# Patch embedding of a vision layer: fp32 products of K=96 replaced by three fp16 terms of K=128

## The chip, the cores and the metric

The kernel runs on one core of a Trainium2 chip. The metric is the time of one execution on the device, in microseconds; a kernel's time is the median of its runs. A profile of one execution more shows where the time lies.

## The reference: what is computed

64 images of 3 x 224 x 224 pass through three stages, all in fp32 (heads H = 12, width 192, 8 experts).

```python
h = einsum('bnd,hd->bnh', patchify(x, 16), W) + b      # 196 tokens of 768 pixels per image
xn = layernorm(layernorm(h)) * ln_w
Q = xn * W_qk                                          # per head
attn = softmax(causal(Q @ Q.T / sqrt(192)))
out = attn @ (xn - mean(wte, axis=0)) / position
h = h + concat_heads(out) @ W_o.T
probs = softmax(layernorm(h) @ gate_w.T)               # top 2 of 8 experts, each with a capacity
h = h + weighted sum over the two experts of (t + W2(silu(W1 z) * W3 z))   # t the normed token, z its second norm
```

The change concerns the first line alone: each token is the product of its 768 pixels (three channels, 16 rows, 16 columns) with a matrix of 192 x 768.

## The kernel before

**Stages.** A start loads and turns the weights and sums the 50257 rows of `wte` on DVE (28 portions, L931). Then comes the attention stage, one step per image, and at last the expert stage, 64 chunks of 490 slots. The change touches the start and the attention stage.

**Steps.** `over_steps` (L319) runs the same function `step` on every engine, from At(-1, 1) to two steps after the last image. Two steps form the body of a loop of 29 turns; the first three and the last six are written out. A step has 12 slots, one per head, and several images are in flight in it: its tokens are computed in slots 5 to 11 of the step two before its own and in slots 0 to 3 of the next one, its first norm follows in slots 4 to 7, its second norm, its gate and its scatter to the experts' slots (`BUF`) come in the two steps after its own. Each engine works through its own list in order; between engines there are semaphores only.

**One slot.** For head h, ACT and DVE make the fp16 high and low parts of Q (`high_l` L809, `low_l` L979 and L982, both of these with two operands in SBUF), PE makes the scores (L582), DVE the maximum (L968), ACT the exponentials (L828), POOL scales them (`P`, L1260, two slots later), PE transposes them (`turn`, L590, four slots later), ACT and DVE split them into high and low (L816, L990). In even slots PE sums over V for two heads (`sum_v`, L603 to L613), from which ACT and DVE make OT (L834, L836, L1149, L1152), and in odd slots it projects (L626).

**POOL in a step.** Beside P: the powers for the first norm in slot 6 (L1280 to L1286), for the second in slot 7 (L1267 to L1274), in slot 8 a copy of xn (L1289, on which PE's transposes L653 in slot 9 wait) and V32 (L1291), in slot 9 the copies to V, in slot 10 the scatter of 196 rows to BUF by four indirect DMAs (L1319).

**Tokens.** `load_x` (L353) brings an image to `X` by 6 transfers, after the image before has been aligned. In `X`, 96 partitions hold three groups of 32 image rows; `align` (L777, on ACT, nine copies, slots 3 to 11) brings the 8-pixel runs of each patch to `xtok`, fp32, two buffers. `tok` (L555) multiplies: for each half of an image 8 products of K=96, spread over the slots by `TOK_SLOTS` and `TOK_STEPS`. The result stands in `pACC`; DVE adds the bias in slot 4 (L1051). L1017, the sum of projection and tokens of the image before, runs once per step, in slot 6.

**SP's queue.** In each step `load_x` of the image three ahead comes first; in the steps -1, 0 and 1 then follow 22, 22 and 20 stores of empty slots to BUF (`empty_slots`, L416); at last the store of `hout`, which waits for DVE. In slot 11 of step 1 POOL waits until all 64 stores of empty slots have landed, ahead of its first scatter.

## Time and profile before

| | us |
|---|---|
| median of 3 runs without a profile | 3954.23 (3953.89 to 3974.33) |
| the profiled execution | 3993.67 |
| its span from the first to the last instruction | 3991.8 |
| start, until the tokens of image 0 begin | 0 to 189.67 |
| attention stage | to about 2930 |
| expert stage | from there on |

Busy shares of the span: PE 89%, DVE 74%, ACT 68%, POOL 56%. The span holds the work of the queues between the first and the last instruction; the time of the profiled execution has some 2 us around it. The views used below: the chain that ended last (followed back from the last instruction, each step to what released it), the timeline of an engine (start, length, idle time before it and what ended that), the windows (busy time per engine in a stretch, with the granted clock of TensorE as a share of 2.4 GHz), and the queue of SP. A busy PE counts overlapping, pipelined instructions; how far two starts lie apart says more than a length.

### The profile page before, as it was taken

To read this page: it belongs to the slowest core of one execution; us is meant where nothing else is said; L and a number is where in the kernel's file an instruction comes from. 1 tells how busy PE (TensorE), PEld (TensorE's weight loads), DVE (VectorE), ACT (ScalarE), POOL (GpSimd) and SP (SyncE) were. 2 spreads that over 40 slices of the span, in tenths; PEclk is the share of its full clock that TensorE was granted. 3 is DMA by queue.
4 is the path that set the end of the run, shared out by engine and by line. 5 is a ranking of instruction groups with operands and counts; after the bars stand their busy time and mean duration, and the time that the engine had idled before them with its cause. 6 is when DMAs were issued, how large, how long until landed. Compare 5 with 4: busy or idle time off the path is not lost.

```text
span 3991.8 us, 113926 instructions
## 1 busy us (share of the span) xinstructions
PE 3544.0 (89%) x34868; PEld 3031.0 (76%) x34868; DVE 2963.2 (74%) x10928; ACT 2710.0 (68%) x8224; POOL 2224.6 (56%) x4063
## 2 busy tenths in 40 slices
PE   2289999999999999999999999999979999999994
PEld 1188888888888888888888888889856666666663
DVE  6879989898888888888888889889944444444431
ACT  1188888788788788788788778788735545555552
POOL 0046656555556556556556556556646656566664
PEclk9999999999999999999999999999989999999997
DMA  7871211211211211211111211111023333333335
GB/s 231 274 240 35 51 35 37 49 35 36 49 35 39 46 35 36 49 35 41 45 35 38 47 35 43 42 35 39 11 49 60 62 59 60 58 63 60 59 55 122
...
## 3 DMA queue, kind: packets, MB, share of 16 engines
...
q14 instruction: 181, 1.48, 0.1%
...
## 4 chain that ended last, share of the span: by engine, by line
PE 35%; DVE 28%; issue 19%; POOL 11%; ACT 3%; SPq 1%; DVEq 1%; DMA 1%; POOLq 1%; ACTq 0%
PE banks L626 7%; POOL SUM L1347 7%; PE banks L582 6%; DVE PT L990 4%; PE banks L564 4%; PE banks L518 4%; DVE L L982 3%; PE banks L721 3%; DVE banks L968 3%; PE banks L590 3%; DVE L L979 3%; PE banks L610 2%; PE banks L603 2%; DVE OT L1152 2%; DVE wpart L931 2%
## 5 line engine op out<-in xcount | busy, mean ns | idle before, releaser
L1260 POOL TENSOR_SCALAR P<-P,rinv,nreg 98x98 f32<-98x98 f32 (+1 forms) x1536 | 795.6, 527 | 846.6 <-DVE rinv L1007 841.2
L1347 POOL DMA_INDIRECT SUM<-stream,desti x320 | 523.6, 1636 | 352.5 <-issue 337.7
L626 PE MATMUL banks<-wo,OT 128*98 128x192 f16 x6912 | 655.8, 251 | 26.6 <-DVE OT L1152 25.5
L828 ACT ACTIVATE P<-banks,nm 98x98 f32<-98x98 f32 (+1 forms) x1536 | 570.4, 377 | 143.7 <-DVE nm L968 140.5
L582 PE MATMUL banks<-XT,L 128*98 128x98 f16 (+1 forms) x7680 | 655.5, 234 | 1.7 <-DVE L L982 1.7
L626 PEld LDWEIGHTS banks<-wo,OT 128*98 128x98 f16 x6912 | 600.3, 127 | 49.6 <-DVE OT L1152 46.3
L809 ACT ACTIVATE L<-xT,q 128x196 f16<-128x196 f32 x1536 | 617.7, 452 | 9.3
L518 PE MATMUL banks<-zT,w13t 128*128 128x490 f16 x2560 | 574.9, 372 | 19.9 <-DVE w2t L953 11.5
L564 PE MATMUL banks<-wtok,X 96*98 96x192 f32 x2048 | 551.6, 379 | 0.7 <-DVE hbuf L1051 0.7
L582 PEld LDWEIGHTS banks<-XT,L 128*98 128x98 f16 x7680 | 540.1, 130 | 3.3 <-DVE L L982 2.3
L1172 DVE TENSOR_TENSOR raw<-banks,raw 128x490 f32<-128x490 f32 x256 | 171.1, 668 | 483.3 <-ACT raw L869 477.1
L816 ACT ACTIVATE PT<-banks 98x294 f16<-98x294 f32 x768 | 310.9, 405 | 246.9 <-PE banks L590 246.5
L968 DVE CUSTOM_DVE_ANT_0 banks<-banks,mask 98x98 f32<-98x98 f32 (+1 forms) x1536 | 437.2, 324 | 4.4 <-issue 0.7
L518 PEld LDWEIGHTS banks<-zT,w13t 128*128 128x128 f16 x2560 | 240.4, 97 | 258.6 <-issue 15.9
L564 PEld LDWEIGHTS banks<-wtok,X 96*98 96x98 f32 x2048 | 431.3, 274 | 1.7 <-issue 1.0
L990 DVE TENSOR_TENSOR PT<-banks,PT 98x294 f16<-98x294 f32 x768 | 356.9, 465 | 90.3 <-ACT PT L816 67.8
L789 ACT ACTIVATE X<-X 32x560 f32<-32x560 f32 (+1 forms) x576 | 367.0, 637 | 80.2 <-PE banks L564 61.3
L590 PE MATMUL banks<-id,P 98*98 98x98 f32 x2304 | 335.5, 255 | 86.8 <-issue 41.2
L982 DVE SCALAR_TENSOR_TENSOR L<-xT,q,L 64x196 f16<-64x196 f32 x768 | 398.3, 519 | 11.1
L979 DVE SCALAR_TENSOR_TENSOR L<-xT,q,L 128x196 f16<-128x196 f32 x768 | 366.2, 477 | 44.6 <-ACT L L809 44.3
L721 PE MATMUL banks<-w2t,X 128*98 128x192 f16 x3840 | 338.3, 247 | 52.9 <-ACT stream L908 51.7
L721 PEld LDWEIGHTS banks<-w2t,X 128*98 128x98 f16 x3840 | 322.0, 124 | 76.5 <-ACT stream L908 62.5
...
## 6 DMA issues: line engine op xcount, KB each, us to landing
X<-x SPq DMA_DIRECT2D x384, 189.0 KB, 3.9
...
```

The source lines that it names most:

```text
L518: mm = pe.matmul(o, w13t[:, pe_, w, col:col + 128], zT[:, pc, z, :], start=(n == 0), stop=(n == 4))
L564: mm = pe.matmul(pACC[0:R, half * E:half * E + E], xtok[:, at.par, R * half:R * half + R, q], wtok[:, q, :], start=(q == 0), stop=(q == 7))
L582: mm = pe.matmul(o, Lh[:, lp, s], XT[:, at.par, part, ab, 0:cols], start=(n == 0), stop=(n == 4))
L626: mm = pe.matmul(o, OT[:, p, op, k, R * half:R * half + R], wo[:, wp, 3 * q + k, :], start=(q == 0 and half == 0 and k == 0 and (op, wp) = ...
L721: mm = pe.matmul(o, act[:, pc, ap, k, R * m:R * m + R], w2t[:, pe_, wp, k, :], start=(n == 0 and k == 0 and ap == 0 and wp == 0), stop=(k ...
L809: sc.activation(L[:, h % 3, k, :], xT[:, at.par, ab, :], ACT.Copy, scale=q2[:, ab, h:h + 1]).then_inc(lhi, 1)
L828: sc.activation(P[:, h % 4, cols], banks[0:R, h % 2, cols], ACT.Exp, bias=nm[:, h % 2, half:half + 1], scale=-1.0, accum_out=sums[:, h % 4 ...
L968: top_of = ve.tensor_tensor_reduce(out=o, in0=o, in1=mask[:, R - R * half:TOK], scale=-SC, scalar=3e38, op0=ALU.add, op1=ALU.min, accum_ou ...
L982: ve.scalar_tensor_tensor(out=Lh[64:128, 2, :], in0=xT[64:128, at.par, 1, :], scalar=q2[64:128, 1, h:h + 1], in1=Lh[64:128, 2, :], op0=ALU ...
L990: ve.tensor_tensor(PT[:, (h // 2) % 2, 1, h % 2, :], pT[0:R, 0:3 * R], PT[:, (h // 2) % 2, 0, h % 2, :], ALU.subtract).then_inc(pt_lo, 1)
L1260: po.tensor_scalar(P[:, h % 4, cols], P[:, h % 4, cols], rinv[:, h % 4, half:half + 1], nreg[:, half:half + 1], ALU.mult, ALU.mult).then_i ...
L1347: po.indirect_dma_start(SUM, bass.IndirectOffsetOnAxis(ap=desti[:, pc, m, :], axis=0), yout[:, pc, m, :], None, bounds_check=N + CHUNK - 1 ...
```

## The change

`X` now holds the image eight times, each copy shifted by two more pixels: partition 8r + k has row r of each patch row from pixel 2k on. So a partition holds, for every patch, the pixels that six products of K=128 need (three channels times two neighbouring pixels). The loads become 16 transfers per image, two halves of eight, each with its own semaphore; a half is loaded once POOL is through with that half of the image before. ACT converts the pixels to fp16 (`high_x`, six pieces per image, slots 4 to 9), POOL subtracts the high part from the fp32 pixels and writes the rest as fp16 (`low_x`, slots 5 to 10), both writing contiguously to `xtok`. W is scaled by 256 and split into high and low in the same way at the start (six rounds of transposes instead of eight). Each half of an image takes 18 fp16 products: high x high, low x high, high x low, for six groups of pixels. The bias is added after a scaling by 1/256. `X` is longer, so `rows`, `zT` and `raw2` now share memory. `load_x` in a step is for the image four ahead instead of three, and image 2 is loaded at the end of the start.

```diff
 W13S, W2S = 16.0, 16.0
+WTS = 2.0 ** 8
 SC = 1.0 / (QS * float(E) ** 0.5)
...
 TOK_SLOTS = [5, 6, 7, 8, 9, 10, 11, 0, 1, 2, 3]
-TOK_STEPS = [3, 2, 2, 2, 1, 1, 1, 1, 1, 1, 1]
+TOK_STEPS = [6, 5, 5, 5, 3, 2, 2, 2, 2, 2, 2]
+PIECES = [28, 28, 42, 28, 28, 42]
+PIECE_AT = [0, 28, 56, 98, 126, 154]
 WROWS = 14
...
 WREST = VOCAB - WCHUNKS * WROWS * 128
-XCOLS = SIDE - 8
+XCOLS = SIDE - 14
 class At:
...
         empty = sb("empty", [R, 5, ROW])
-        wtok = sb("wtok", [96, 8, E])
+        wtok = sb("wtok", [128, 2, 6, E], F16)
         btok = sb("btok", [R, E])
...
         raw = sb("raw", [128, 2304])
-        raw2 = sb("raw2", [64, 2304])
-        small = sb("small", [12, 6, 256])
-        X = sb("X", [128, GRID * SIDE + 2 * 8 * TOK])
-        ximg = X[0:96, 0:GRID * SIDE].rearrange("p (m w) -> p m w", w=SIDE)
-        xtok = X[0:96, GRID * SIDE:].rearrange("p (c n q) -> p c n q", c=2, q=8)
+        small = sb("small", [12, 3, 256])
+        X = sb("X", [128, 3 * GRID * SIDE])
+        xblk = X[:].rearrange("p (b w) -> p b w", w=PATCH)
+        xtok = sb("xtok", [128, 2, 2, TOK, 6], F16)
         hbuf = sb("hbuf", [R, 2, 2, E])
...
         hout = sb("hout", [R, 2, 2, E])
-        rows = sb("rows", [R, 2, 5, ROW])
-        zT = sb("zT", [128, 2, 3, CHUNK], F16)
+        slots = sb("slots", [128, 10 * ROW + 3 * CHUNK])
+        rows = slots[0:R, 0:10 * ROW].rearrange("p (c r e) -> p c r e", c=2, r=5)
+        zT = slots[:, 10 * ROW:].bitcast(F16).rearrange("p (c a s) -> p c a s", c=2, a=3)
+        raw2 = slots[0:64, 0:2304]
         w13t = sb("w13t", [128, 2, 4, 2 * HID], F16)
...
         empty_out = sem("empty_out")
-        x_in = sem("x_in")
-        x_al = sem("x_al")
+        x_in = [sem(f"x_in{i}") for i in range(2)]
+        x_hi = sem("x_hi")
+        x_lo = sem("x_lo")
+        wtok_lo = sem("wtok_lo")
         tok_done = sem("tok_done")
...
                 eng.wait_ge(s, n)
+        def pixels_of(u):
+            return xblk[:, 3 * PIECE_AT[u]:3 * (PIECE_AT[u] + PIECES[u]), 0:2]
+        def tokens_of(plane, u):
+            return plane[:, PIECE_AT[u]:PIECE_AT[u] + PIECES[u], :].rearrange("p n (j q) -> p (n j) q", q=2)
         def wait_first(eng, s, n):
...
             def load_x(at):
-                wait_first(sp, x_al, 9 * at.t)
                 for half in (0, 1):
-                    src = x[bass.ds(at.t, 1), :, :, 8 * half:8 * half + XCOLS].rearrange("o c h w -> (o c h) w")
-                    src = src.rearrange("(m g r) w -> g r m w", g=3, r=PATCH)
-                    for g in range(3):
-                        sp.dma_start(X[32 * g + half:32 * g + 32:2, 0:GRID * SIDE].rearrange("p (m w) -> p m w", w=SIDE)[:, :, 0:XCOLS],
-                                     src[g]).then_inc(x_in, 16)
+                    wait_first(sp, x_lo, 6 * (at.t - 1) + 3 * half + 3)
+                    m, n = 21 * half, 21
+                    rows_of = x[bass.ds(at.t, 1)].rearrange("o c h w -> (o c h) w")[m * PATCH:(m + n) * PATCH, :]
+                    for k in range(8):
+                        dst = X[k:128:8, m * SIDE:(m + n) * SIDE].rearrange("p (b w) -> p b w", w=SIDE)[:, :, 0:XCOLS]
+                        src = rows_of[:, 2 * k:2 * k + XCOLS].rearrange("(b r) w -> r b w", r=PATCH)
+                        sp.dma_start(dst, src).then_inc(x_in[half], 16)
             def load_wte(k):
...
             load_wte(2)
-            sp.wait_ge(pt_done, 17)
+            sp.wait_ge(pt_done, 13)
             for r, lo, hi in ((raw, 0, 128), (raw2, 128, E)):
...
             sp.dma_start(stream[0:WREST, WCHUNKS % 3, 0:E], wte[WCHUNKS * WROWS * 128:VOCAB, :]).then_inc(w_in[WCHUNKS % 3], 16)
+            load_x(At(1, 0))
             sp.wait_ge(fill_ready, 1)
...
                 if nxt:
-                    a = at.shift(3)
+                    a = at.shift(4)
                     if not (isinstance(a.t, int) and a.t >= IMAGES):
...
             pe.wait_ge(raw2_in, 16)
-            for q in range(8):
+            for q in range(6):
                 if q >= 2:
-                    pe.wait_ge(pt_act, 2 + q - 1)
-                bank = banks[0:96, q % 2, 0:E]
-                sel = raw[:, 0:768].rearrange("p (k q) -> p k q", q=8)[:, :, q]
-                sel2 = raw2[:, 0:768].rearrange("p (k q) -> p k q", q=8)[:, :, q]
+                    pe.wait_ge(wtok_lo, q - 1)
+                bank = banks[:, q % 2, 0:E]
+                sel = raw[:, 0:768].rearrange("p (j k q) -> p j k q", j=3, q=2)[:, q // 2, :, q % 2]
+                sel2 = raw2[:, 0:768].rearrange("p (j k q) -> p j k q", j=3, q=2)[:, q // 2, :, q % 2]
                 pe.transpose(bank[:, 0:128], sel, id32[:]).then_inc(pt_done, 1)
...
                     n = 3 * q + k
-                    pe.wait_ge(pt_dve, n) if n >= 2 else pe.wait_ge(pt_act, 10)
+                    pe.wait_ge(pt_dve, n) if n >= 2 else pe.wait_ge(wtok_lo, 6)
                     bank = banks[:, n % 2, 0:E]
...
                 if i == 0:
-                    pe.wait_ge(x_al, 9 * (at.t + 1))
+                    pe.wait_ge(x_lo, 6 * (at.t + 1))
                     wait(pe, h_done, at.t)
...
                 for n in range(first, first + TOK_STEPS[i]):
-                    half, q = n // 8, n % 8
-                    mm = pe.matmul(pACC[0:R, half * E:half * E + E], xtok[:, at.par, R * half:R * half + R, q],
-                                   wtok[:, q, :], start=(q == 0), stop=(q == 7))
+                    half, q, k = n // 18, n // 3 % 6, n % 3
+                    xp, wp = ((0, 0), (1, 0), (0, 1))[k]
+                    mm = pe.matmul(pACC[0:R, half * E:half * E + E], xtok[:, at.par, xp, R * half:R * half + R, q],
+                                   wtok[:, wp, q, :], start=(q == 0 and k == 0), stop=(q == 5 and k == 2))
                 if i == len(TOK_STEPS) - 1:
...
             sc.activation(nwT[:], pT[:, 16:32].rearrange("p (a b) -> p a b", a=2), ACT.Copy, scale=W13S).then_inc(pt_act, 1)
-            for q in range(8):
+            for q in range(6):
                 sc.wait_ge(pt_done, 3 + 2 * q)
-                sc.activation(wtok[:, q, :], banks[0:96, q % 2, 0:E], ACT.Copy).then_inc(pt_act, 1)
+                sc.activation(wtok[:, 0, q, :], banks[:, q % 2, 0:E], ACT.Copy, scale=WTS).then_inc(pt_act, 1)
             for n in range(3 * PAIRS):
-                sc.wait_ge(pt_done, 18 + n)
+                sc.wait_ge(pt_done, 14 + n)
                 sc.activation(wo[:, 0, n, :], banks[:, n % 2, 0:E], ACT.Copy, scale=WOS).then_inc(pt_act, 1)
...
                               ACT.Copy, scale=W2S).then_inc(u2_hi, 1)
-            def align(at, n):
-                j, g = n // 3, n % 3
-                lo, hi = -(-(GRID * g - j) // 3), (GRID * g + GRID - 1 - j) // 3 + 1
-                if n == 0:
-                    sc.wait_ge(x_in, 96 * (at.t + 1))
+            def high_x(at, u):
+                if u == 0:
                     wait(sc, tok_done, at.t - 1)
-                col = PATCH * (3 * lo + j - GRID * g)
-                src = ximg[32 * g:32 * g + 32, :, col:col + 3 * PATCH * (hi - lo - 1) + 8]
-                src = bass.AP(src.tensor, src.offset, [*src.ap[:2], [3 * PATCH, hi - lo], [1, 8]])
-                dst = xtok[32 * j:32 * j + 32, at.par].rearrange("p (m i) q -> p m i q", i=GRID)[:, :, lo:hi, :]
-                sc.activation(dst, src, ACT.Copy).then_inc(x_al, 1)
-            for n in range(9):
-                align(At(0, 0), n)
+                sc.wait_ge(x_in[u // 3], 128 * (at.t + 1))
+                sc.activation(tokens_of(xtok[:, at.par, 0], u), pixels_of(u), ACT.Copy).then_inc(x_hi, 1)
+            for u in range(6):
+                high_x(At(0, 0), u)
             for v in range(PER_EXPERT):
...
                 unit2(v, v % 2, 0, v // 2)
-            for n in range(9):
-                align(At(0, 1), n)
+            for u in range(6):
+                high_x(At(0, 1), u)
             sc.wait_ge(w_sum, WCHUNKS + 1)
...
                         sc.activation(OT[:, k % 2, 0, 2, :], pOB[:, 0:TOK], ACT.Copy, scale=OS).then_inc(ot_hi, 1)
-                    if nxt and s >= 3:
+                    if nxt and 4 <= s < 10:
                         a = at.shift(3)
                         if not (isinstance(a.t, int) and a.t >= IMAGES):
-                            align(a, s - 3)
+                            high_x(a, s - 4)
                     if prev2 and s == 2:
...
                     wte_next[0] += 1
+            for q in range(6):
+                ve.wait_ge(pt_act, 3 + q)
+                ve.scalar_tensor_tensor(out=wtok[:, 1, q, :], in0=banks[:, q % 2, 0:E], scalar=WTS, in1=wtok[:, 0, q, :],
+                                        op0=ALU.mult, op1=ALU.subtract).then_inc(wtok_lo, 1)
             wte_rows()
...
             for n in range(3 * PAIRS):
-                ve.wait_ge(pt_act, 11 + n)
+                ve.wait_ge(pt_act, 9 + n)
                 ve.scalar_tensor_tensor(out=wo[:, 1, n, :], in0=banks[:, n % 2, 0:E], scalar=WOS, in1=wo[:, 0, n, :],
...
                             ve.wait_ge(bc_in, 32)
-                        ve.tensor_tensor(hbuf[:, up.par], pACC[0:R, 0:2 * E].rearrange("p (a e) -> p a e", a=2),
-                                         btok[:].rearrange("p (o e) -> p o e", o=1).to_broadcast([R, 2, E]), ALU.add).then_inc(h_done, 1)
+                        ve.scalar_tensor_tensor(out=hbuf[:, up.par], in0=pACC[0:R, 0:2 * E].rearrange("p (a e) -> p a e", a=2), scalar=1.0 / WTS,
+                                                in1=btok[:].rearrange("p (o e) -> p o e", o=1).to_broadcast([R, 2, E]),
+                                                op0=ALU.mult, op1=ALU.add).then_inc(h_done, 1)
                     if nxt and s == 5:
...
             po.tensor_scalar(nreg[:], nreg[:], PS, None, ALU.mult).then_inc(c_ready, 1)
+            def low_x(at, u):
+                wait_first(po, x_hi, 6 * at.t + u + 1)
+                po.tensor_tensor(tokens_of(xtok[:, at.par, 1], u), pixels_of(u), tokens_of(xtok[:, at.par, 0], u),
+                                 ALU.subtract).then_inc(x_lo, 1)
             po.wait_ge(c_ready, 1)
+            for t in (0, 1):
+                for u in range(6):
+                    low_x(At(0, t), u)
             po.wait_ge(pt_dve, 1)
-            po.wait_ge(pt_act, 2 + 8 + 3 * PAIRS + 1)
+            po.wait_ge(pt_act, 2 + 6 + 3 * PAIRS + 1)
             def step(at, nxt, main, prev, prev2):
...
                         po.tensor_tensor(pw1[:, 5, :], pw1[:, 4, :], pw1[:, 1, :], ALU.mult).then_inc(r1_done, 1)
+                    if nxt and 5 <= s < 11:
+                        a = at.shift(3)
+                        if not (isinstance(a.t, int) and a.t >= IMAGES):
+                            low_x(a, s - 5)
                     if nxt and s == 8:
```

## Rows read from the trace of the kernel before

**Rows 1.** The chain that ended last, its shares of the span by engine.

```profile
PE 35%; DVE 28%; issue 19%; POOL 11%; ACT 3%; SPq 1%; DVEq 1%; DMA 1%; POOLq 1%; ACTq 0%
```

**Rows 2.** Timeline of DVE, L1017: start us, length us, engine, line, operation, out<-in.

```profile
1531.85 0.55 DVE L1017 SCALAR_TENSOR_TENSOR h<-banks,h 98x384 f32<-98x384 f32 x1
...
1577.16 0.55 DVE L1017 SCALAR_TENSOR_TENSOR h<-banks,h 98x384 f32<-98x384 f32 x1
...
1617.28 0.55 DVE L1017 SCALAR_TENSOR_TENSOR h<-banks,h 98x384 f32<-98x384 f32 x1
...
2769.53 0.55 DVE L1017 SCALAR_TENSOR_TENSOR h<-banks,h 98x384 f32<-98x384 f32 x1
...
2808.24 0.55 DVE L1017 SCALAR_TENSOR_TENSOR h<-banks,h 98x384 f32<-98x384 f32 x1
```

**Rows 3.** Timeline of DVE in slots 8, 2 and 4; in brackets idle before, releaser.

```profile
1586.75 0.84 DVE L979 SCALAR_TENSOR_TENSOR L<-xT,q,L 128x196 f16<-128x196 f32 x1
...
1605.10 0.57 DVE L1149 SCALAR_TENSOR_TENSOR OT<-banks,OT 128x392 f16<-128x392 f32 x1 [0.54 <-ACT OT L836]
...
1609.34 0.42 DVE L979 SCALAR_TENSOR_TENSOR L<-xT,q,L 128x196 f16<-128x196 f32 x1 [0.57 <-ACT L L809]
```

**Rows 4.** Timeline of PE in slots 9, 11, 0 and 1 of that step.

```profile
1586.64 0.55 PE L653 MATMUL banks<-id,xn 98*128 98x98 f32 x4 [0.45 <-POOL xn L1289]
...
1593.70 1.65 PE L626 MATMUL banks<-wo,OT 128*98 128x192 f16 x18
1595.18 0.61 PE L564 MATMUL banks<-wtok,X 96*98 96x192 f32 x2
1595.63 0.42 PE L590 MATMUL banks<-id,P 98*98 98x98 f32 x3
...
1599.49 0.46 PE L590 MATMUL banks<-id,P 98*98 98x98 f32 x3
```

**Rows 5.** Timeline of POOL in slots 7, 8, 10 and after the scatter.

```profile
1581.67 0.22 POOL L1267 TENSOR_SCALAR pw<-mv 98x2 f32<-98x2 f32 x1 [0.43 <-DVE mv L1027]
...
1586.38 1.00 POOL L1291 TENSOR_TENSOR V<-xn,avg 98x384 f32<-98x384 f32 x1
...
1590.09 1.02 POOL L1260 TENSOR_SCALAR P<-P,rinv,nreg 98x98 f32<-98x98 f32 x2 [0.89 <-DVE rinv L1007]
...
1598.06 1.81 POOL L1260 TENSOR_SCALAR P<-P,rinv,nreg 98x98 f32<-98x98 f32 x4
```

**Rows 6.** Timeline of DVE: the strided sum over wte, two contiguous subtractions.

```profile
39.00 4.66 DVE L931 TENSOR_REDUCE wpart<-stream 128x192 f32<-128x2688 f32 x1 [0.24 <-PE banks L495]
...
1595.16 0.28 DVE L1044 TENSOR_TENSOR zrow<-z,zrow 98x128 f16<-98x128 f32 x1
1595.37 0.55 DVE L1077 TENSOR_TENSOR V<-V 98x384 f16<-98x384 f32 x1
```

**Rows 7.** Timeline of PE at the jump back to the loop's start.

```profile
1552.77 0.45 PE L590 MATMUL banks<-id,P 98*98 98x98 f32 x3 [2.37 <-POOL P L1260]
```

**Rows 8.** Windows: stretch, length, busy of PE, PEld, DVE, ACT, POOL, clock, DMA, GB/s.

```profile
1554.00:1561.00 7.00, 7.00 (x51) 6.83 (x49) 4.16 (x22) 3.66 (x14) 2.15 (x6) 0.52 0.71 168
```

**Rows 9.** Timeline of SP's queue: issue of images 0 and 1, of empty slots.

```profile
4.52 3.93 SPq L362 DMA_DIRECT2D X<-x  x6
...
101.03 4.53 SPq L362 DMA_DIRECT2D X<-x  x6
...
251.39 24.80 SPq L418 DMA_DIRECT2D BUF<-empty  x20
```

**Rows 10.** Timeline of PE at the start: W_o, expert weights, tokens of image 0.

```profile
35.64 2.35 PE L506 MATMUL banks<-id,raw 128*128 128x128 f32 x6 [17.20 <-DMA raw<-L_attn_W_o]
...
113.60 0.47 PE L537 MATMUL banks<-id,r 128*128 128x128 f32 x1 [10.69 <-DMA r<-L_ffn_w]
...
189.67 8.61 PE L564 MATMUL banks<-wtok,X 96*98 96x192 f32 x32
```

**Rows 11.** Timeline of ACT in step 0: the first alignment of image 3.

```profile
221.27 0.67 ACT L789 ACTIVATE X<-X 32x560 f32<-32x560 f32 x1 [6.37 <-DMA X<-x]
```

## The prediction

> **What bounds the kernel now.** I read four views in this order: the chain that ended last, the starts of one instruction that runs once per image, the timeline of one image on each engine, and the DMA queue at the start. The chain is shared by PE (35%) and DVE (28%), with POOL at 11% and ACT at 3% [rows 1]: no single engine is the bound, so PE work is not worth its length. L1017 runs once per image, and its starts give the length of a step: 45.31 us for the step that crosses the end of the two-image loop, 40.12 us for the other, and 38.71 us in the tail, where the tokens are still computed but no image is loaded or aligned any more [rows 2]. In the 40.12 us step DVE stands idle for 0.54 us before L1149, which waits for PE through ACT, and for 0.57 us before L979, which waits for ACT, which aligns late because it waits for the last token matmul [rows 3]; its other gaps are small. So with PE and ACT free of all token work a step still takes DVE some 39 us (40.12 - 0.54 - 0.57 = 39.01; the tail's 38.71 agrees). That is the limit on the gain: 1.1 to 1.4 us per step.
>
> **PE.** Per image 16 fp32 products of two instructions go (0.45 us each, from 1595.18 to 1595.63): 7.2 us. In their place come 36 fp16 products of 192 columns; 18 of this shape take 1.48 us, from 1593.70 to 1595.18 [rows 4], so 36 take 3.0. PE saves 4.2 us per image, but only in the slots where PE leads (11, 0, 1, 2, 3; 0.45 becomes 0.17, 0.28 us each, 1.4 us per step) can it reach the end; elsewhere DVE hides it.
>
> **ACT.** Nine aligning copies become six shorter ones, and the wait for the last token matmul moves from slot 3 to slot 4. DVE's 0.57 us before L979 goes; the rest of ACT's saving is hidden under DVE.
>
> **POOL.** Six subtractions low_x per image are new, in slots 5 to 10, each ahead of POOL's later work in its slot. Each waits for high_x of ACT, one slot earlier, so this wait ends early. The trace has no such strided subtraction. Below, the nearest row is a two-operand subtraction of 384 elements in 1.00 us [rows 5]: 0.44 us for 168 elements and 0.66 for 252. Above, a strided DVE read takes 4.66 us for 2688 elements, 1.73 ns each, against (0.55 - 0.28) us for 256 more contiguous ones, 1.05 ns [rows 6]: a factor 1.65, so 0.72 and 1.08. Nothing is taken from POOL, which excludes a cost below zero. I take 0.67 and 0.89, nearer the upper end, because a short instruction has a fixed part that its share of a long one leaves out.
>
> The Trainium skill, SBUF — State Buffer, Specifications, asks for two hits in each 16-byte line for full bandwidth, and low_x reads two floats in every 64 bytes; by it reading is not slower, the low prices hold, and the loop below gives back 42 us instead of costing 9. No run here shows it yet.
>
> Who waits for POOL? In the 40.12 us step POOL waits 0.43 us before L1267 (slot 7) and 0.89 us before the P of slot 10 [rows 5]; these absorb part of the load. From slot 6 on the pieces bring 0.67 - 0.43 = 0.24, then 0.89, then 0.67: L1289 starts 1.80 us late. PE's transposes L653 already wait 0.45 us for L1289 [rows 4]; PE, 0.28 ahead by its shorter token work, is 1.5 us late in slot 9, of which DVE loses between none and all; I take 0.7, as it uses PE's sums a slot later. Then 0.67 - 0.89 + 0.89 makes the scatter, and the four P after it at 1598.06, 2.47 us late. The first two of them, ready halfway, at 1598.97, are taken up by PE at 1599.49 [rows 4, 5]; now they come at 1601.44, 1.95 us late. Less 0.28 of token work, the sums reach L1149 in slot 2 1.67 us after their present time. With the 0.57 us won in slot 4 the step becomes 40.12 + 1.67 - 0.57 = 41.2 us; with the low prices the same sum gives 40.1, with the high ones 41.8.
>
> Beside that, DVE operations with both operands in SBUF run longer while POOL works: L979 took 0.84 us beside the 1.00 us subtraction against 0.42 elsewhere [rows 3, 5]. A slot of 3.3 us holds two such operations; a low_x meets one every other time and costs it between nothing and 0.42 us, say 0.15: an estimate of 0.45 us per step. It lies inside the 1.67 us (DVE arrives later and waits less).
>
> In the step across the loop's end PE stands 2.37 us at the jump [rows 7], and POOL catches up under that. There the token saving counts: 0.28 us in three slots and twice that in two after the jump, where the granted clock is 0.52, the lower level of 1.2 GHz [rows 8]; 1.96 us, less 0.45 and 0.7 lost by DVE: -0.8 us. A pair of steps is +1.1 - 0.8 = +0.3; 29 pairs, **+9 us** (-42 with the low prices, +32 with the high).
>
> **Loads.** An image was 6 transfers, 1344 runs of 864 B, in 3.93 us on SP's queue; it is 16 of 336 runs of 840 B, four times the runs, so 15.7 us [rows 9]. In the loop that fits the 40 us: the halves are free from slots 7 and 10 and needed in slots 4 and 7 of the next step. Queued behind SP's new waits is the store of hout, about 10 us later, needed only two steps on: nothing. At the start nothing hides it:
> - Image 0, ahead of W_o in the queue, for which PE waits 17.20 us [rows 9, 10]: +11.8.
> - Image 1: 4.53 becomes 15.7, and PE waits 10.69 us for the r loads behind it [rows 9, 10]: +11.2.
> - Tokens of image 0: 8.61 us on the path [rows 10], now 36 products, 3.0 to 4: -5.
> - Image 3 no longer queues behind 22 stores of empty slots (ACT waited 6.37 us [rows 11]); image 2 comes about 2 later: -4.
> - The empty slots: load_x now waits for low_x of the same step, slots 7 and 10, and that step's stores queue behind it. In slot 11 of step 1 POOL waits until all 64 stores have landed. Before, the last 20 were out from 251.39 to 276.19 [rows 9], ahead of that slot. Now the queue holds, from about 202 us on, four images (63 us) and 64 stores (80 us), until about 346; POOL reaches its wait near 298 and PE runs dry some 6 later: **+42**, bounds 25 and 50.
>
> The preparation of W (six rounds instead of eight, six DVE steps more) lies under the load of image 0, which covers it until 20 us; uncovered it costs under 3 us. The bias keeps its 384 elements. That rows, zT and raw2 share memory orders nothing: raw2 is last read long before the experts.
>
> **Sum.** 11.8 + 11.2 - 5 - 4 + 42 + 9 = +65 us on the profiled execution's 3993.67 us. That execution lies 39 us over the median without a profile, 3954.23; I put the same difference on the median: **4019 us**.
>
> **Rivals.**
> (a) POOL's delay is hidden and every step falls to DVE's limit. It decides at one point: the P of slot 11 is ready before PE asks for it in slot 1. Then the even step is 39.0 (-1.1), the other -2.0, 29 pairs -90, and with the +56 of the start 3920; if the empty stores stall only 25, 3903. For it: PE's 4.2 us are real and POOL waits for DVE in most slots. Against it: little of that waiting lies between slots 6 and 11.
> (b) DVE is blocked for most of each low_x: 0.6 us six times, 3.6 us in 60 steps, 216 us, and the start's 56: 4226. For it L979's 0.84; against it that L979 lost less than half of the subtraction's length.
> The Trainium skill, SBUF — State Buffer, Who interferes with whom, has (b) as its rule: a DVE instruction with two SBUF inputs and a GpSimd one that reads SBUF lock each other out for the whole instruction. The row agrees in part: 0.42 us lost beside 1.00.
> (c) The change moves almost nothing: the stores stall 25 us and the loop gives back 1 us a pair: 3954 + 39 - 29 = 3964.
> (d) PE's new waits of about 2 us lower its clock in each even step, as after the 2.37 us at the jump: 3 us in 30 steps more, 90; 4109.
>
> **Chances.** Forecast 0.47, (a) 0.20, (b) 0.06, (c) 0.17, (d) 0.10. A measurement of this kernel tells 0.5%, about 20 us, from no change. Of (a) 0.16 lies below 3934 and 0.04 within; of (c) 0.13 within; of the forecast 0.06 within, where low prices meet a short stall: faster 0.16, same 0.23, slower 0.61. The forecast alone spans 3951 (low price, 25) to 4050 (high price, 50); with the nearer parts of (a) and (d) the range is 3925 to 4110.
>
> **What would show it.** An image's token matmuls at 3.0 us of PE; low_x at 0.67 and 0.89; L653 and the turn of slot 1 waiting for POOL; L1017 41.2 and 44.5 us apart; one stall of some 40 us near 300 us, in which POOL waits for stores. If POOL still waits for DVE in slot 10, or the steps are near 39, (a) is right. If the stores are out before POOL asks, the start is mis-sized.

## The result, and the profile after

The changed kernel takes 4418.78 us (median of 4 runs, 4414.79 to 4421.43), the kernel before, timed beside it, 3962.7 us: a ratio of 1.115, 95% interval 1.112 to 1.118. The forecast was 4019 us in a range of 3925 to 4110: slower, as predicted, but by 456 us and not by 65. The profiled execution of the changed kernel has a span of 4418.6 us, that of before 3991.8: 426.8 us to explain.

The chain that ended last, by engine, answers [rows 1]. "Issue" is time in which the engine waited for nothing that the profile shows. It has grown from 19 to 22%, SP's queue from 1 to 5%; PE and DVE have a smaller share than before.

```profile
PE 29%; DVE 26%; issue 22%; POOL 13%; SPq 5%; ACT 2%; DMA 1%; POOLq 1%; DVEq 1%; ACTq 0%
```

The timeline of DVE at L1027, which was L1017 and answers [rows 2] (start us, length us, engine, line, operation, out<-in):

```profile
1368.62 0.55 DVE L1027 SCALAR_TENSOR_TENSOR h<-banks,h 98x384 f32<-98x384 f32 x1
...
1410.50 0.55 DVE L1027 SCALAR_TENSOR_TENSOR h<-banks,h 98x384 f32<-98x384 f32 x1
...
1465.39 0.55 DVE L1027 SCALAR_TENSOR_TENSOR h<-banks,h 98x384 f32<-98x384 f32 x1
```

The even step, the one that stays inside the loop's body, is 41.88 us (40.12 before; forecast 41.2); the crossing step, the one that holds the jump from the loop's end to its start, is 54.89 (45.31 before; forecast 44.5). From here on a step is counted between two additions of the bias to the tokens (hbuf, L1061, before L1051), read off DVE's timeline, because that instruction runs for every image from image 0 on. So counted, the means over 29 even and 28 crossing steps are 39.82 and 45.31 before, 41.05 and 56.10 after. The 426.8 us are then, in order of time:

| stretch | before, us | after, us | difference |
|---|---|---|---|
| up to the tokens of image 0 | 198.3 | 228.0 | +29.7 |
| the next three steps | 101.3 | 162.0 | +60.7 |
| 29 even steps | 39.82 each | 41.05 each | +35.7 |
| 28 crossing steps | 45.31 each | 56.10 each | +302 |
| the last three steps, the experts | 1268.6 | 1267.2 | -1 |

So 302 of the 427 us lie at the jump back to the loop's start. The same place on each engine, one jump, from the timelines (in brackets: idle us before, and what ended it). DVE:

```profile
1431.28 0.74 DVE L1153 SCALAR_TENSOR_TENSOR hout<-xf,kw,h 98x192 f32<-98x192 f32 x2
1438.58 0.17 DVE L1017 RECIPROCAL rinv<-sums 98x2 f32<-98x2 f32 x1 [6.56 <-issue]
```

PE:

```profile
1430.52 0.43 PE L577 MATMUL banks<-wtok,xtok 128*98 128x192 f16 x2
1438.70 0.72 PE L603 MATMUL banks<-id,P 98*98 98x98 f32 x3 [7.74 <-issue]
```

SP's queue:

```profile
1419.55 17.54 SPq L374 DMA_DIRECT2D X<-x  x16
```

PE and DVE both stand still and wait for nothing that the profile shows, and both start again at 1438.6 to 1438.7; before, PE stood 2.37 us at this place [rows 7] and DVE 1.05:

```profile
1552.35 0.17 DVE L1007 RECIPROCAL rinv<-sums 98x2 f32<-98x2 f32 x1 [1.05 <-issue]
```

Over the kernel, after and then before (engine, tile, line, waited for: us in total, times, longest):

```profile
DVE rinv L1017 <- issue: 177.4, 28, 6.7
```

```profile
DVE rinv L1007 <- issue: 33.4, 28, 1.5
```

That is 6.3 us a jump, 1.2 before. The image load, which before was issued behind the jump, now begins in slot 7 and fills the DMA engines across it. The jump is not a place where the engines wait for SP, which is still issuing: at another jump DVE went on at 1243.88 us while SP was at its store of hout (the same held at half of the 28 jumps).

```profile
1243.08 1.43 SPq L445 DMA_DIRECT2D SUM<-hout  x1
```

```profile
1243.88 0.17 DVE L1017 RECIPROCAL rinv<-sums 98x2 f32<-98x2 f32 x1 [6.40 <-issue]
```

The DMA queues in the windows 1435 to 1436 us after, then 1549 to 1551 us before (queue, kind: packets, MB, share of 16 engines), of which only the queues of kind "instruction" matter here:

```profile
q1 hardware_dynamic: 193, 0.15, 62.3%
q8 instruction: 1, 0.02, 6.7%
q14 instruction: 1, 0.01, 3.9%
```

```profile
q8 instruction: 1, 0.02, 3.4%
q14 instruction: 1, 0.01, 1.8%
```

One packet each of q8 and q14 moves shortly ahead of every restart; q1 carries the image. Before, they moved between 1549 and 1551 us, while DVE still worked (its last operation ended at 1551.3), and DVE went on at 1552.35. After, they moved at 1435 to 1436, some 3 us after DVE had run dry at 1432.0, and DVE went on at 1438.58. At all 28 jumps DVE goes on 2.2 to 3.3 us (before) and 2.6 to 3.2 us (after) behind the start of q8's packet. What has moved is the packet: on average it starts 1.6 us before the end of DVE's work in the kernel before, and 3.6 us behind it in the changed one. Packets of these two queues move all through the loop, some nine and five in two steps, so it is not their moving as such that costs; which engine's instructions a packet holds the trace does not say.

The windows behind the jump (stretch, length, busy us of PE, PEld, DVE, ACT and POOL, granted clock, DMA share, GB/s):

```profile
1437.00:1440.00 3.00, 1.30 (x6) 0.94 (x7) 1.40 (x7) 0.54 (x3) 1.08 (x3) 0.50 1.06 238
1440.00:1443.00 3.00, 3.00 (x25) 2.71 (x24) 0.63 (x2) 1.20 (x6) 0.76 (x2) 0.50 1.13 187
```

PE comes back at a granted clock of 0.50, the lower level of 1.2 GHz, and the DMA engines stay full until about 1445. Before, the clock was as low at the same place [rows 8], but for less long. One whole crossing step, before and then after:

```profile
1183.81:1229.42 45.61, 41.92 (x426) 38.78 (x425) 37.59 (x157) 34.17 (x113) 24.60 (x52) 0.93 0.16 38
```

```profile
1403.23:1458.96 55.73, 41.40 (x434) 38.08 (x432) 40.04 (x158) 29.69 (x108) 27.87 (x58) 0.88 0.49 92
```

With two levels, 0.5 and 1, these means stand for some 6 and 13 us at the lower one; the even steps beside them have 1.00. DVE's time in the crossing step, over the 28, splits the 10.8 us: +5.1 its wait at the jump, +3.7 its waits for PE's sums and transposes (through ACT) behind it, +2.5 longer work of its own, the rest -0.5. How much of the 3.7 is the lower clock and how much the late P of POOL is not separated.

The even step, DVE's busiest lines that changed (second number behind the bar: mean ns):

```profile
L989 DVE SCALAR_TENSOR_TENSOR L<-xT,q,L 128x196 f16<-128x196 f32 x12 | 6.5, 541 | 0.0
L992 DVE SCALAR_TENSOR_TENSOR L<-xT,q,L 64x196 f16<-64x196 f32 x12 | 6.5, 541 | 0.2
...
L1041 DVE TENSOR_SCALAR xf<-h,mv,pw 98x192 f32<-98x192 f32 x2 | 1.5, 772 | 0.0
L1048 DVE TENSOR_SCALAR z<-xf,pw 98x192 f32<-98x192 f32 x2 | 1.0, 556 | 0.0
```

In an even step of before:

```profile
L979 DVE SCALAR_TENSOR_TENSOR L<-xT,q,L 128x196 f16<-128x196 f32 x12 | 5.8, 484 | 0.6 <-ACT L L809 0.6
...
L1031 DVE TENSOR_SCALAR xf<-h,mv,pw 98x192 f32<-98x192 f32 x2 | 0.7, 374 | 0.0
```

L982 and L1038 had 516 and 438 ns there. And the waits of DVE in the even step after (engine, line, waited for: us, times, longest), all that there are:

```profile
DVE OT L1160 <- ACT OT L842: 0.2, 1, 0.2
```

Before it had two waits of 0.54 and 0.57 us in such a step [rows 3]. It now hardly waits: it is the bound of the even step, with longer instructions.

The start, on PE and POOL, answers [rows 9, 10]:

```profile
52.62 0.47 PE L518 MATMUL banks<-id,raw 128*128 128x128 f32 x1 [34.66 <-DMA slots<-L_attn_W_o]
...
146.46 0.48 PE L549 MATMUL banks<-id,r 128*128 128x128 f32 x1 [27.80 <-DMA r<-L_ffn_w]
...
380.65 0.73 PE L603 MATMUL banks<-id,P 98*98 98x98 f32 x3 [51.07 <-POOL P L1280]
```

```profile
379.68 0.91 POOL L1280 TENSOR_SCALAR P<-P,rinv,nreg 98x98 f32<-98x98 f32 x2 [57.82 <-DMA BUF<-empty]
```

and on SP's queue:

```profile
4.53 19.02 SPq L374 DMA_DIRECT2D X<-x  x16
...
273.16 26.90 SPq L374 DMA_DIRECT2D X<-x  x16
300.11 20.62 SPq L430 DMA_DIRECT2D BUF<-empty  x22
...
320.78 27.80 SPq L374 DMA_DIRECT2D X<-x  x16
348.62 23.55 SPq L430 DMA_DIRECT2D BUF<-empty  x20
```

### The profile page after: what moved, and what is told of

It reads as the page before. It is cut to its first block, busy times and chain, and to the rows that moved or that the text cites. A ratio compares the mean times of both kernels' runs of the same rounds, so it can differ in the third digit from the quotient of the medians.

```text
span 4418.6 us, 117238 instructions
## 1 busy us (share of the span) xinstructions
PE 3501.3 (79%) x35120; PEld 2985.1 (68%) x35120; DVE 3098.1 (70%) x10934; ACT 2439.5 (55%) x8030; POOL 2426.2 (55%) x4447
## 3 DMA queue, kind: packets, MB, share of 16 engines
q8 instruction: 316, 5.18, 0.5%
## 4 chain that ended last, share of the span: by engine, by line
PE 29%; DVE 26%; issue 22%; POOL 13%; SPq 5%; ACT 2%; DMA 1%; POOLq 1%; DVEq 1%; ACTq 0%
POOL SUM L1371 7%; PE banks L639 6%; PE banks L595 4%; DVE L L992 4%; PE banks L603 3%; DVE PT L1000 3%; PE banks L734 3%; SPq L374 3%; DVE banks L978 3%; DVE L L989 3%; PE banks L616 2%; PE banks L530 2%; PE banks L623 2%; POOL BUF L1343 2%; POOL P L1280 2%
## 5 line engine op out<-in xcount | busy, mean ns | idle before, releaser
L1280 POOL TENSOR_SCALAR P<-P,rinv,nreg 98x98 f32<-98x98 f32 (+1 forms) x1536 | 782.5, 518 | 1057.9 <-DVE rinv L1017 997.3
L639 PE MATMUL banks<-wo,OT 128*98 128x192 f16 x6912 | 679.9, 256 | 55.2 <-DVE OT L1163 47.5
L639 PEld LDWEIGHTS banks<-wo,OT 128*98 128x98 f16 x6912 | 618.0, 130 | 85.3 <-DVE OT L1163 81.3
L530 PE MATMUL banks<-slots,w13t 128*128 128x490 f16 x2560 | 573.3, 371 | 18.8 <-DVE w2t L963 11.1
L603 PEld LDWEIGHTS banks<-id,P 98*98 98x98 f32 x2304 | 233.4, 137 | 413.9 <-issue 346.3
L989 DVE SCALAR_TENSOR_TENSOR L<-xT,q,L 128x196 f16<-128x196 f32 x768 | 420.2, 547 | 11.4 <-ACT L L815 11.3
L577 PE MATMUL banks<-wtok,xtok 128*98 128x192 f16 x2304 | 426.1, 301 | 0.7 <-DVE hbuf L1061 0.7
L992 DVE SCALAR_TENSOR_TENSOR L<-xT,q,L 64x196 f16<-64x196 f32 x768 | 417.8, 544 | 11.1
L530 PEld LDWEIGHTS banks<-slots,w13t 128*128 128x128 f16 x2560 | 240.1, 97 | 256.7 <-issue 14.1
L577 PEld LDWEIGHTS banks<-wtok,xtok 128*98 128x98 f16 x2304 | 367.5, 227 | 1.0 <-issue 0.9
```

Of the source, the lines that this page charges most:

```text
L530: mm = pe.matmul(o, w13t[:, pe_, w, col:col + 128], zT[:, pc, z, :], start=(n == 0), stop=(n == 4))
L577: mm = pe.matmul(pACC[0:R, half * E:half * E + E], xtok[:, at.par, xp, R * half:R * half + R, q], wtok[:, wp, q, :], start=(q == 0 and k = ...
L603: mm = pe.transpose(pT[0:R, R * k:R * k + R], P[:, h % 4, R * k:R * k + R], id32[0:R, 0:R])
L639: mm = pe.matmul(o, OT[:, p, op, k, R * half:R * half + R], wo[:, wp, 3 * q + k, :], start=(q == 0 and half == 0 and k == 0 and (op, wp) = ...
L992: ve.scalar_tensor_tensor(out=Lh[64:128, 2, :], in0=xT[64:128, at.par, 1, :], scalar=q2[64:128, 1, h:h + 1], in1=Lh[64:128, 2, :], op0=ALU ...
L1280: po.tensor_scalar(P[:, h % 4, cols], P[:, h % 4, cols], rinv[:, h % 4, half:half + 1], nreg[:, half:half + 1], ALU.mult, ALU.mult).then_i ...
```

## The experiments

The question was why the crossing step grew by 10.8 us. The theory: the instructions behind the jump arrive by DMA, in the packets of the queues of kind "instruction", and they are late because the image load fills the DMA engines at that moment. Rivals: POOL is late by low_x and PE and DVE pay for it there; the loop body has more instructions; the step of that parity has more work of its own. Times without an interval are one run; beside them the kernel before took 3968 to 3986 us.

| run | total, us | even step | crossing step | first step, then the next three |
|---|---|---|---|---|
| before | 3962.7 | 39.82 | 45.31 | 198.3, 101.3 |
| after | 4418.8 | 41.05 | 56.10 | 228.0, 162.0 |
| load behind the jump | 4312.6 | 42.44 | 51.20 | 228.5, 141.0 |
| a quarter of the load | 4221.4 | 41.04 | 48.91 | 228.4, 163.7 |
| half rows | 4189.7 | 41.06 | 47.85 | 228.2, 161.1 |
| no low_x | 4197.5 | 39.02 | 50.08 | 229.1, 162.8 |
| quarter load, no low_x | 4059.7 | 39.06 | 45.31 | 229.5, 160.1 |
| before plus traffic | 4292.9 | 42.55 | 52.02 | 198.5, 126.9 |
| empties first | 4398.0 | 41.06 | 55.98 | 229.1, 140.7 |
| before, loop written out | 3803.2 | 39.24 | 39.27 | 195.5, 102.7 |
| after, loop written out | 3930.9 | 39.87 | 39.88 | 230.0, 161.0 |
| low_x in idle slots | 4180.5 | 43.35 | 45.99 | 228.9, 129.9 |
| the same, written out | 4123.4 | 43.68 | 43.71 | 229.1, 129.7 |

**The old kernel with the new traffic.**

```diff
                     if not (isinstance(a.t, int) and a.t >= IMAGES):
                         load_x(a)
+                        if not (isinstance(at.t, int) and at.t < 1):
+                            traffic(at, a)
+            def traffic(at, a):
+                wait_first(sp, x_al, 9 * a.t + 5)
...
+                for half in (0, 1):
...
+                    for k in range(8):
...
+                        sp.dma_start(dst, src).then_inc(dum, 16)
```

> The kernel before with nothing of the change but its traffic: from slot 7 of every step SP also issues 16 transfers of 288 runs of 840 B from the same image into a buffer that is free then (18 of 21 rows of blocks a half). No engine waits for them until after the images. Theory (instructions behind the load): the crossing step rises from 45.2 to 51 to 56 us, the even step stays within 0.5 us of 40.1, total 3954 + 29 x 8 = about 4190. Rivals (POOL's lag, or the loop body): the crossing step stays within 1 us of 45.2, total under 4000; a slower load of its own image, now behind the traffic in SP's queue, could show as ACT waiting for X in slot 3 of either step.

The crossing step rose from 45.31 to 52.02 us with nothing else of the change in the kernel. DVE's wait there is 176.3 us in 28 jumps, as in the changed kernel. At one jump its timeline shows it, and the window 1335.5 to 1336.5 us the two late packets:

```profile
1339.05 0.17 DVE L1024 RECIPROCAL rinv<-sums 98x2 f32<-98x2 f32 x1 [6.33 <-issue]
```

```profile
q8 instruction: 1, 0.02, 6.6%
q14 instruction: 1, 0.01, 3.8%
```

DVE again goes on some 3 us behind them. Of the 6.7 us of the crossing step 5.1 are this wait, and 1.6 are waits for PE's results behind it. The even step rose too, against the half microsecond that was expected: its own image load now stood behind the traffic in SP's queue, and ACT waited for X in slot 3 (113.6 us in 31 waits). That part says nothing of the jump. The rivals that need low_x, or a longer loop body on PE and DVE, do not apply to this kernel.

**A quarter of the load, and half of its bytes.**

```diff
-                    for k in range(8):
+                    for k in range(8 if isinstance(at.t, int) and at.t < 6 else 2):
```

> The changed kernel with two of the eight copies loaded for images 6 and later (the other partitions keep what an earlier image left, so the tokens are those of mixed images); waits, order and all instructions on PE, ACT, DVE and POOL stay, the traffic falls to a quarter. Theory (instructions after the jump wait behind the load's transfers): both quarter loads of 4.4 us end before the jump, so the crossing step falls to 44 to 47 us, the even step stays at 41.9, the start with its stall stays, total 4420 - 29 x 9.5 = about 4145. Rival (POOL late by low_x): 54 to 56, total 4420. Rival (longer loop body): SP has 12 transfers fewer, the other engines the same; 54 to 56, total 4410.

```diff
+                        w = XCOLS if isinstance(at.t, int) and at.t < 6 else XCOLS // 2
...
-                        src = rows_of[:, 2 * k:2 * k + XCOLS].rearrange("(b r) w -> r b w", r=PATCH)
+                        src = rows_of[:, 2 * k:2 * k + w].rearrange("(b r) w -> r b w", r=PATCH)
```

> The changed kernel with runs of 420 B in place of 840 B for images 6 and later: as many transfers and runs, from the same slots, half the bytes (the right half of each row keeps what an earlier image left, so those tokens are left out of the result). Theory (what the instructions behind the jump meet is counted in runs, not bytes): the load still takes 15 to 18 us on SP's queue, and the crossing step stays at 54 to 57 us; total 4390 to 4430. Rival (it is the bytes): the load takes 8 to 9 us and ends near the jump, the crossing step falls to 47 to 51 us; total 4180 to 4290. The even step is 41.05 in both.

A quarter of the load gave back 7.2 of the 10.8 us; 48.91 us is above the 44 to 47 expected, since low_x has a share too (below). The waits, first those of the quarter, then those of the half rows (in that kernel the line has moved by one):

```profile
PE banks L603 <- POOL P L1280: 141.0, 30, 51.5
...
DVE rinv L1017 <- issue: 39.9, 28, 1.9
```

```profile
PE banks L604 <- POOL P L1281: 130.9, 29, 50.4
...
DVE rinv L1018 <- issue: 56.2, 28, 3.0
```

DVE's wait at the jump is nearly that of before (33.4), and PE waits for POOL's P again, as in [rows 7], instead of for nothing visible. The half rows spoke against what was written down as the theory for them: with as many runs of half the length the crossing step fell to 47.85, so the number of runs alone does not decide. They do not show the bytes by themselves to be the cause: SP's queue took 13.69 us for the sixteen transfers, between the two expectations and below the 17.54 after, and the DMA engines, in one jump, were quiet some 2 us after DVE went on and not some 7. Shown is that a load which is nearly through by the jump costs little there.

**The load behind the jump.**

```diff
-            load_x(At(1, 0))
...
-                    a = at.shift(4)
+                    a = at.shift(3)
                     if not (isinstance(a.t, int) and a.t >= IMAGES):
+                        wait_first(sp, hcopy_done, at.t)
                         load_x(a)
```

> The changed kernel with the load of an image moved to the other side of the loop's end: it is issued in the next step, after POOL's copy of h2 in slot 0, and not from slot 7 of the step before. Bytes, runs and all computation stay. Theory (the instructions after the jump come over a DMA queue and wait there while the image load fills the DMA engines): the loop-crossing step falls from 55.3 to 44 to 47 us, PE's idle time before L603 put down to issue from 282 us to under 100, the even step stays at 41.9. The stores of empty slots no longer queue behind a load of a later image, so of the 52 us stall at the start some 10 remain; in all 4420 - 29 x 9.5 - 40 = about 4100 us. Rival (POOL is late by low_x and this is what the crossing step pays): it stays at 54 to 56 us, total 4370. Rival (the loop body has more instructions to bring in, whatever else moves): 53 to 56, total 4370.

```profile
ACT xtok L795 <- DMA X<-x: 385.7, 113, 25.3
...
DVE L L989 <- ACT L L815: 230.0, 57, 24.5
...
DVE rinv L1017 <- issue: 31.6, 28, 1.5
```

The wait at the jump is back at that of before (31.6 us in 28 jumps, 177.4 after), but the time is not: the load now comes too late for high_x, ACT waits 385.7 us for it, and DVE waits for ACT. The crossing step of 51.20 us holds a new wait of 5.3 us on average (DVE for ACT's high part of Q) in the place of the old one, which the expectation of 44 to 47 had left out.

**Without low_x, and without both.**

```diff
-                    wait_first(sp, x_lo, 6 * (at.t - 1) + 3 * half + 3)
+                    wait_first(sp, x_lo if isinstance(at.t, int) and at.t < 3 else x_hi, 6 * (at.t - 1) + 3 * half + 3)
...
-                    if nxt and 5 <= s < 11:
-                        a = at.shift(3)
-                        if not (isinstance(a.t, int) and a.t >= IMAGES):
-                            low_x(a, s - 5)
```

> The changed kernel without the six low_x per step on POOL inside the steps (the products with the low plane still run, on what the set-up left there, so that term is left out of the result); whoever waited for low_x of images 2 and later waits for high_x, so the load starts about one slot (3 us) earlier. Steps are counted between successive tok additions into hbuf (even 41.05, crossing 56.2 in the changed kernel; 39.8 and 45.4 before). Theory (POOL's low_x makes DVE's own instructions longer): DVE waits for nothing in the even step, so it falls by what DVE's instructions lose, to 38.5 to 39.3 us, and the means of xf and of L's two lines go back to 373, 482 and 516 ns. Rival (low_x makes POOL late and PE waits for it, the forecast's own reason): DVE's means stay near 558 and 546 ns and the step falls only as its waits do, to 40 to 41. For the crossing step: the theory of the instructions behind the load gives 50 to 54 us, POOL's lag as the cause of its growth 45 to 47. Total 4420 - 30 x 2 - 29 x 4 = about 4240, with POOL's lag 4060.

> The two cuts at once: two of eight copies loaded from image 6 on, and no low_x inside the steps (both left out of the result as before). The crossing step is longer than the even one by 5.6 us before, 15.1 in the changed kernel, 7.9 with the quarter load, 11.0 without low_x. Theory (traffic at the jump is the 7 us, and the rest is POOL, which has low_x and its other work to catch up on while P is wanted right behind the jump): with both gone the excess is that of before, 5 to 6 us, so 44 to 45 us beside 39.0. Rival (without low_x the load only began and ended a slot earlier, POOL has no part): the excess stays that of the quarter load, 7.5 to 9, so 46.5 to 48 us. Total 4198 - 29 x 5.5 = about 4040, by the rival 4110.

In the even step DVE's four lines went back to their old length:

```profile
L992 DVE SCALAR_TENSOR_TENSOR L<-xT,q,L 64x196 f16<-64x196 f32 x12 | 6.2, 515 | 0.2
...
L989 DVE SCALAR_TENSOR_TENSOR L<-xT,q,L 128x196 f16<-128x196 f32 x12 | 5.8, 484 | 0.0
...
L1048 DVE TENSOR_SCALAR z<-xf,pw 98x192 f32<-98x192 f32 x2 | 0.8, 437 | 0.0
...
L1041 DVE TENSOR_SCALAR xf<-h,mv,pw 98x192 f32<-98x192 f32 x2 | 0.7, 374 | 0.0
```

12 x (541 - 484) + 12 x (541 - 515) + 2 x (772 - 374) + 2 x (556 - 437) ns = 2.0 us, which is the whole fall of the even step, 41.05 to 39.02. So low_x costs the even step 2.0 us by making DVE's instructions longer, and the rest of the change gives back 39.82 - 39.02 = 0.8.

The crossing step fell to 50.08 without low_x, by 6.0 us, though the load stayed; so low_x has a share in it. It has none in the wait at the jump:

```profile
DVE rinv L1017 <- issue: 177.3, 28, 6.9
```

What fell are DVE's own work, by 2.6 us a step, and its waits behind the jump, by 3.4. The load also starts a slot earlier in this run, which is not separated from it. With the quarter load as well the step is 45.31, exactly that of before. The excess over the even step is 6.2 us there, 5.5 before: between the two expectations; the length itself is nearer the first. The two causes do not add up independently. With the load taken away first, the 10.8 us are 7.2 for the traffic (56.10 to 48.91) and 3.6 for low_x (48.91 to 45.31); the other way round they are 6.0 for low_x and 4.8 for the traffic. The 3.6 are 2.6 of DVE's longer instructions and 1.0 of its waits. No run takes the lower clock behind the jump away by itself.

**The loop written out.**

```diff
-            with eng.Fori(1, last - 1) as j:
+            for j in range(1, last - 1):
                 for par in (0, 1):
                     step(At(j, par), True, True, True, True)
```

> The kernel before with its loop of 29 x 2 steps written out, so that no engine jumps back; nothing else is changed. Theory (the 5.6 us by which the crossing step is longer is the wait for the instructions after the jump and the lower clock behind it): every step is 39.8 us, total 3969 - 29 x 5.6 = about 3805. Rival (the step of that parity is longer for its own work): the two lengths stay at 39.8 and 45.4, total 3960 to 3975. If instructions that were not run before come more slowly than those of a loop, all steps grow and the total is over 3970.

> The changed kernel with its loop written out. Theory (the image load costs only where a jump meets it): every step is 41.05 us, total 4420 - 29 x 15.1 = about 3980. Rival (the load takes from the instructions in every step, and only the prefetch of a loop hides it): steps of 43 us and more, total over 4090. Rival (POOL's lag from low_x is paid once in two steps): the longer step stays, 50 us or more.

> The kernel before with its loop written out, timed against the kernel before: 3805 against 3968 in the first look, so a ratio of 0.959 (0.957 to 0.962). Nothing of the change is in it.

The kernel before, written out, took 3803.15 us (4 runs, 3800.09 to 3805.18), a ratio of 0.956 to the kernel before, 95% interval 0.952 to 0.960: faster than both kernels. Steps of both parities (those that the loop would make even and crossing) are 39.2 to 39.3 us. The changed kernel, written out, took 3930.9: its full load runs in every step, and all steps are 39.9 us, 1.2 under what was expected. So neither the load alone nor the parity is the cause; it takes the load and the jump together. The queues of kind "instruction" still carry packets in the written-out kernels (257 of q8 before, 259 after; 316 in the loop's kernels), and nothing waits for them that the profile shows. One step of the changed kernel written out, from DVE's timeline:

```profile
1228.32 0.55 DVE L1061 SCALAR_TENSOR_TENSOR hbuf<-banks,btok 98x384 f32<-98x384 f32 x1
...
1268.20 0.55 DVE L1061 SCALAR_TENSOR_TENSOR hbuf<-banks,btok 98x384 f32<-98x384 f32 x1
```

Beside each other, written out, the change still costs 0.6 us a step and about 90 us at the start. The even steps themselves also became shorter by the writing out (39.82 to 39.24, 41.05 to 39.87): nearly all of the first is L's two lines, 12.0 to 11.5 us a step, and 0.8 us of the second are L's lines and xf. Why is not shown.

**The start.**

```diff
+                if isinstance(at.t, int) and at.t < 2:
+                    third = -(-CHUNKS // 3)
+                    empty_slots((at.t + 1) * third, min((at.t + 2) * third, CHUNKS))
                 if nxt:
                     a = at.shift(4)
...
                         load_x(a)
-                if isinstance(at.t, int) and at.t < 2:
```

> The changed kernel with the stores of empty slots ahead of the image load in SP's queue in the first three steps. Theory (the 52 us that PE stands in the second step is the last stores queued behind two image loads): the gap of 103.4 us between the third and the fourth addition into hbuf falls to 40 to 60, and ACT waits some 10 to 20 us for the now later images 3 and 4; total 4420 - 35 = about 4385. Rival (the stores are slow because the DMA engines are full, whatever their order): the gap stays over 90, total 4410 to 4430. The loop is the same in both, 41.05 and 56.2.

The three gaps of 23.3, 35.4 and 103.4 us became 22.9, 59.6 and 58.3: together 21 us less. The order in SP's queue makes the stall, but most of it moves: ACT now waits 47.7 us for X of the next images. There is more to load and store in these steps than they cover.

**low_x in POOL's idle slots.**

```diff
-                    if nxt and 5 <= s < 11:
+                    if nxt and (s == 11 or s < 5):
+                        a, u = (at.shift(3), 0) if s == 11 else (at.shift(2), s + 1)
...
-                    if isinstance(at.t, int) and at.t == 1 and s == 11:
-                        wait_first(po, empty_out, 16 * CHUNKS)
                     if prev2 and s == 10:
+                        po.wait_ge(empty_out, 16 * CHUNKS)
```

(high_x moves to slots 5 to 10, and the load is that of image at + 3.)

> The changed kernel with three moves and all its work: low_x goes from slots 5 to 10 to slot 11 and slots 0 to 4 of the next step, where POOL has little else; high_x runs in slots 5 to 10; so X comes free after slots 1 and 4, and the load starts on the far side of the jump by itself; POOL waits for the stores of empty slots only ahead of the first scatter. Theory (DVE loses what its operations with both inputs in SBUF meet of low_x; xf and z, in slots 8 and 9, then meet none): even step 39.3 to 40.3, xf back at 372 ns; crossing step 45 to 47; the gap at the start under 60; total about 4040. Rival (the load is late for high_x again): even step 41 to 43 with ACT waiting for X; total 4150. Rival (low_x in slots 0 to 4 makes P late for PE, on POOL's own queue): PE waits for POOL P, even step over 41.

> The same three moves with the loop written out. Theory: no jump, DVE's loss small: 39.2 to 39.9 us in every step, total 3931 - 60 (start) - 58 x 0.3 = about 3855; it stays above the kernel before written out (3805) by the longer start and by what DVE still loses. Rival (the tokens in fp16 are worth 1.2 us a step once nothing covers it): 38.3 to 38.7, total about 3790, under the kernel before written out.

The crossing step fell to 45.99 and the start by 32 us, as expected; the even step rose to 43.35, as the first rival had it and a little more: ACT waits 233.7 us for X. And DVE's loss only changed its place. In a step without such a wait:

```profile
L991 DVE SCALAR_TENSOR_TENSOR L<-xT,q,L 64x196 f16<-64x196 f32 x12 | 7.8, 653 | 0.2
L988 DVE SCALAR_TENSOR_TENSOR L<-xT,q,L 128x196 f16<-128x196 f32 x12 | 7.0, 582 | 0.0
```

xf and z are free of low_x again (374 and 442 ns), but L's two lines lose 12 x (98 + 137) ns = 2.8 us. Written out, where about 3855 was expected, it is slower than the plain changed kernel written out, 4123 against 3931: the late load stays, and ACT waits 318.8 us for X.

## Why the prediction was right or wrong

**The crossing step, forecast at -0.8, measured at +10.8 us (+10.2 on average by L1017 and L1027).** This is the step that failed, and it is one sentence on the load: "In the loop that fits the 40 us". It fits them, and the transfers are in time for high_x. But the price of the load was looked for only in who waits for its data. What else moves over the DMA engines in slots 7 to 1 was not asked, though [rows 7] has the jump there and the page of before lists two queues of kind "instruction". The forecast even used the 2.37 us of [rows 7] as cover under which POOL catches up; it put them down to POOL's P alone, while DVE's 1.05 us of "issue" beside them said that something else was late at this place too. In its place the runs showed DVE's wait at the jump, 6.3 us in place of 1.2, which comes with the traffic alone, falls to 1.4 with a quarter of the load and is gone without the jump; the rest of the 10.8 us are longer work of DVE beside low_x and later results of PE behind the jump. None of the rivals named it, so all were out of reach: 28 x 10.8 = 302 of the 427 us.

The Trainium skill, Runtime: NRT & Kernel Launch, Instruction fetch mechanics, says that a taken branch to a page that is not at hand forces a DMA fetch of it before execution goes on. The traces agree: one packet of 16.4 KB of q8 (5.18 MB in 316) and one of q14 ahead of the restart, and no such wait in the loop written out. The page gives no price; here DVE's wait is 1.2 us a jump with quiet DMA engines and 6.3 us with the load on them.

**The even step, forecast at +1.1 us, measured at +1.2 (by the bias; by L1017 and L1027, on which the forecast stood, 40.12 to 41.88, +1.8).** The number was near and its reason was not; that it came so near is luck. The sum let POOL's lag come back through P and PE's sums to L1160, 1.67 us, and hid DVE's longer instructions (0.45 us) under it. The lag is there, as PE's transposes L666 wait 1.4 us for POOL, but DVE waits 0.2 us in the whole step, so no lag reaches it. Rival (b)'s mechanism was the real one, at 2.0 us a step in place of 3.6: low_x takes 4 x 531 + 2 x 720 ns = 3.6 us of POOL, and DVE loses over half of that. The 0.8 us won against it (most of DVE's waits of [rows 3] gone) leave 1.2.

The Trainium skill, SBUF — State Buffer, Who interferes with whom, had said so: DVE instructions with two SBUF inputs, and its faster two-port modes, shut out GpSimd or are shut out. The rows agree on which lines lose (L989, L992, xf, z; the lines that read PSUM keep their length), but not that the whole of every low_x is lost: 2.0 of 3.6 us. That xf and z, which have one such input, run in a two-port mode no row shows. The forecast gave this rival 0.06 on the strength of one row, L979's 0.84 us [rows 3].

**low_x's own price** was 0.67 and 0.89 us; measured 0.53 and 0.72, above the share of the contiguous row (0.44 and 0.66) and nearer to it than to the upper ends. Since DVE and not POOL was the path of the even step, this size did not matter there.

**PE's tokens**, forecast at 3.0 us an image, take 4.9: at the full granted clock two neighbouring products start 135 ns apart in the loop (1552 pairs), those of L639 82. The 36 of image 0, alone at the start, took 5.39 us. The price came from L626, 18 products of the same shape in 1.48 us [rows 4], but the weights differ. From the page of after, the loads of weights (second number: mean ns):

```profile
L639 PEld LDWEIGHTS banks<-wo,OT 128*98 128x98 f16 x6912 | 618.0, 130 | 85.3 <-DVE OT L1163 81.3
...
L577 PEld LDWEIGHTS banks<-wtok,xtok 128*98 128x98 f16 x2304 | 367.5, 227 | 1.0 <-issue 0.9
```

A column of xtok lies six elements from the next, and its load takes 227 ns against 130. That the spacing is the reason is argued, not shown: no run takes it away. So PE saves 2.3 us and not 4.2 an image. In the even step it is hidden under DVE, as the forecast said of most of it.

**The start, forecast at +56 us, measured at +90.** The mechanisms and their places in the program were right, the sizes too small. Images 0 and 1 take 19.0 and 18.9 us on SP's queue and not 15.7: PE's wait for W_o grew by 34.66 - 17.20 = 17.5 (forecast 11.8), that for r by 27.80 - 10.69 = 17.1 (forecast 11.2), and the tokens of image 0 gave back 3.2 (forecast 5): 31.4, where 29.7 were found. The stall behind the stores of empty slots was forecast at 42, less 4 before it, and is 60.7 in sum. The queue's images 2 to 5 began at 212 us and not at 202, and took 95 us in place of 63 (40.46 for the first two, 26.90 and 27.80 for the others, waits for low_x included); the 64 stores took 64 in place of 80. So the last store left at 372 us and not at 346. PE's 51.07 us for P, and POOL's 57.82 for the stores, stand at the instructions where the prediction put them, POOL's from 322 us on in place of 298.

**ACT, the preparation of W, the bias, the shared memory of rows, zT and raw2**: no cost is seen, as forecast. DVE's 0.57 us before L979 is gone. **Rivals (a) and (c)** had the loop at or under its old time. The condition of (a) held in the even step: PE does not wait for POOL's P there, and DVE's limit is the step; but low_x had moved that limit from some 39 to 41 us. **Rival (d)**, a lower clock in even steps, did not come: the mean granted clock is 0.939 against 0.965, and in the loop the low stretches lie behind the jumps, where PE now stands still for longer; the even steps shown have 1.00.
